# Layer norm of the fifth and ninth row tile moved out of the order of the copies; a group's output moved ahead of the newest tile's masks on VectorE

### What is the reference?

```python
xn = _layernorm(x, axis=-1)                     # x: (2, 8192, 2048)
q = (x @ Wq + bq).reshape(b, h, t, dh)          # x is xn here; h = 16, dh = 128
k = (x @ Wk + bk).reshape(b, t, h, dh).transpose(0, 2, 3, 1)
v = (x @ Wv + bv).reshape(b, t, h, dh).transpose(0, 2, 1, 3)
logits = jnp.einsum('bhtd,bhds->bhts', q, k) * scale
mask = jnp.triu(jnp.full((t, t), -jnp.inf, dtype=x.dtype), k=1)
weights = jax.nn.softmax(logits + mask, axis=-1)
out = jnp.einsum('bhts,bhsd->bhtd', weights, v)
...
x = x + (out @ Wo + bo) + ffn(xn)
```

### What was edited?

Tile 4's layer norm is done on VectorE after group 0 in place of behind the copies of sets 12 to 15, and tile 8's at the ninth V group of chunk 0 (group 40) in place of behind the copies of sets 28 to 31. ScalarE's part moves with them. The sets 16 to 31, which are spread over the K groups of chunk 0, now begin four groups later and are spread over ten groups. In the attention loop VectorE does `normalise` and `out_ev` before `mask(n)` in each round, where it did them after it.

```diff
--- before.py
+++ after.py
@@ -85,8 +85,10 @@
             ng = 4 * self.sub[c] if kind == "V" else 16
             self.grp0[kind, c] = len(self.groups)
 
+
+            late = 4 if (kind, c) == ("K", 0) else 0
             for i in range(ng):
-                lo, hi = (min(m, x * m // (ng - 2)) for x in (i, i + 1))
+                lo, hi = (min(m, max(0, x - late) * m // (ng - 2 - late)) for x in (i, i + 1))
                 self.groups.append((kind, c, i, range(first + lo, first + hi)))
         self.units = [(kind, c) for kind, c, *_ in units]
         self.npg = len(self.groups)
@@ -372,6 +374,9 @@
 
         LAG = 3
         TLAG = LAG + 1
+
+
+        LATE = {4: lambda P: 0, 8: lambda P: P.grp0["V", 0] + 8}
         NRT = 18
 
         def o_acc(s, b):
@@ -881,7 +886,8 @@
 
             def set_step(k):
                 tr_copy(k)
-                ln_step(k // 4 + 1, k % 4)
+                if k // 4 + 1 not in LATE:
+                    ln_step(k // 4 + 1, k % 4)
 
             def v_evict(n):
                 kind, c, i, sets = P.groups[n]
@@ -963,6 +969,10 @@
                     v_evict(n)
                 for k in sets:
                     set_step(k)
+                for t in (4, 8):
+                    if n == LATE[t](P):
+                        for q in range(4):
+                            ln_step(t, q)
                 if n == 3:
                     E.wait_ge(s_awe, 1)
                     E.tensor_scalar(aws[:], aws[:], 1.0, None, op0=ALU.add).then_inc(s_awv, 1)
@@ -1041,16 +1051,16 @@
 
             s_norm = s_ev = 0
             for n in range(P.ntl + TLAG + 2):
-                if n < P.ntl:
-                    h, G, i, ng = P.tl[n]
-                    if P.tiles[G][i][2]:
-                        mask(n)
                 if s_norm < P.ngrp and n == P.lastt[s_norm] + LAG:
                     normalise(s_norm)
                     s_norm += 1
                 if s_ev < P.ngrp - 1 and n == P.lastt[s_ev] + TLAG:
                     out_ev(s_ev)
                     s_ev += 1
+                if n < P.ntl:
+                    h, G, i, ng = P.tl[n]
+                    if P.tiles[G][i][2]:
+                        mask(n)
             for n in range(P.nout):
                 o_evict(n)
                 if n == 0:
@@ -1100,19 +1110,22 @@
                     in_=pf[n % 4][:, 0:w].rearrange("p (g r) -> p g r", r=8),
                     func=AF.Identity, bias=bqs[:, i:i + 1]).then_inc(s_aev, 1)
 
-            for t in range(5):
+            for t in range(4):
                 ln_rstd(t)
             for n, (kind, c, i, sets) in enumerate(P.groups):
                 if kind == "K":
                     k_evict(n)
                 elif kind == "Q":
                     q_evict(n)
+                for t in (4, 8):
+                    if n == LATE[t](P):
+                        ln_rstd(t)
                 if n == 3:
                     E.wait_ge(s_awm, 1)
                     E.activation(out=aws[:], in_=awp[0:1, 0:S], func=AF.Exp, scale=-1.0
                                  ).then_inc(s_awe, 1)
                 for k in sets:
-                    if k % 4 == 2 and k // 4 + 1 < P.nt:
+                    if k % 4 == 2 and k // 4 + 1 < P.nt and k // 4 + 1 not in LATE:
                         ln_rstd(k // 4 + 1)
                 if n == P.grp0["Q", P.nkv] + 4:
```

### What did one profiled run look like?

One profiled execution on the slowest core, in us unless ns is written; L12 is line 12 of the kernel. 1 busy time (PEld: TensorE's weight loads), 2 busy tenths in 40 slices (PEclk: granted clock), 3 DMA queues, 4 the chain that ended last, 5 costly groups with the idle time before them and its releaser, 6 DMA issues.

```text
span 3205.0 us, 57749 instructions; the slowest of 8 cores (3039.2 to 3205.0 us)
## 1 busy us (share of the span) xinstructions
PE 2980.9 (93%) x22960; PEld 1790.6 (56%) x23155; DVE 874.9 (27%) x2073; ACT 1135.4 (35%) x1151; POOL 61.3 (2%) x85
## 2 busy tenths in 40 slices
PE   4389999999999999999999989999999999999997
PEld 2134444444454444444478777777777774444443
DVE  3102322222215433311122222222222223333332
ACT  0010101101100222221288888888888880000000
POOL 1000000000000000000000000000000000000000
PEclk9799999999999999999999999999999999999999
DMA  9921322222472332329431112111121132544542
GB/s 158 159 81 40 93 80 60 79 80 53 111 146 60 102 89 61 65 73 257 147 102 55 55 55 94 55 55 55 56 93 56 55 122 83 192 165 143 164 146 91
DMA packets 178435, 311.49 MB, mean 97 GB/s; under 512 B 74435, under 2 KB 150756, under 8 KB 166244
## 3 DMA queue, kind: packets, MB, share of 16 engines
q1 hardware_dynamic: 131540, 237.13, 21.8%
q0 software_dynamic: 46608, 70.39, 14.3%
HBM read 259.91 MB, written 117.96 MB: 118 GB/s over the span
## 4 chain that ended last, share of the span: by engine, by line
PE 73%; ACT 15%; DMA 5%; issue 4%; DVE 2%; ACTq 0%; DVEq 0%; POOL 0%; POOLq 0%; SPq 0%
PE ps L703 25%; ACT mem L1138 15%; PE ps L826 13%; PE ps L695 13%; PE ps L765 6%; PE ps L787 5%; PE ps L822 3%; PE ps L747 3%; DMA mem<-xb 2%; DMA mem<-wk 2%; PE ps L653 2%; DMA mem<-wv 1%; DVE mem L1016 1%; PE ps L796 1%; DMA mem<-xo_scr 0%
## 5 line engine op out<-in xcount | busy, mean ns | idle before, releaser
L1138 ACT ACTIVATE mem<-ps 128x1536 bf16<-128x1536 f32 (+3 forms) x736 | 917.0, 1319 | 141.4 <-PE ps L765 137.5
L703 PE MATMUL ps<-mem 128*128 128x512 bf16 (+1 forms) x4013 | 879.2, 373 | 6.3 <-DVE mem L877 1.9
L703 PEld LDWEIGHTS ps<-mem 128*128 128x128 bf16 x4096 | 395.1, 98 | 424.1 <-issue 6.6
L787 PE MATMUL ps<-mem 128*128 128x129 bf16 x7936 | 576.0, 220 | 14.3 <-DVE mem L1025 13.6
L765 PE MATMUL ps<-mem 128*128 128x256 bf16 (+2 forms) x4096 | 558.0, 270 | 21.8 <-ACT mem L1138 17.9
L787 PEld LDWEIGHTS ps<-mem 128*128 128x128 bf16 x7936 | 505.4, 98 | 60.0 <-issue 22.8
L826 PE MATMUL ps<-mem 128*128 128x512 bf16 x1935 | 445.9, 379 | 2.6
L695 PE MATMUL ps<-mem 128*128 128x512 bf16 x1932 | 433.3, 379 | 2.8
L765 PEld LDWEIGHTS ps<-mem 128*128 128x128 bf16 x4096 | 337.7, 98 | 108.2 <-issue 43.2
L826 PEld LDWEIGHTS ps<-mem 128*128 128x128 bf16 x1984 | 194.2, 98 | 234.1
L695 PEld LDWEIGHTS ps<-mem 128*128 128x128 bf16 x1984 | 191.6, 98 | 220.3
(11 more groups left out here) (63 smaller groups left out, 827.4 us busy)
## 6 DMA issues: line engine op xcount, KB each, us to landing
mem<-xb SPq DMA_DIRECT2D x31, 1024.0 KB, 8.1
out<-mem SPq DMA_DIRECT2D x31, 1024.0 KB, 5.7
mem<-v_scr SPq DMA_DIRECT2D x16, 999.8 KB, 8.1
mem<-xb POOLq DMA_DIRECT2D x31, 512.0 KB, 5.8
mem<-xq POOLq DMA_DIRECT2D x31, 512.0 KB, 5.6
mem<-kt_scr SPq DMA_DIRECT2D x16, 992.0 KB, 5.0
mem<-qu_scr SPq DMA_DIRECT2D x16, 992.0 KB, 10.1
v_scr<-mem SPq DMA_DIRECT2D x28, 516.0 KB, 4.1
```

Source lines behind the costliest of these rows:

```text
L703: mm = E.matmul(pf[n % 4][:, 0: sub * 128], wblk(R0, i // 4)[:, dc * 512 + (i % 4) * 128: dc * 512 + (i % 4 + 1) * 128], xnt(b)[:, dc * CH ...
L787: mm = E.matmul(o_acc(s, q), ptp(n)[:, c0: c0 + 128], vth(P, h % 2)[:, k * 129:(k + 1) * 129], start=(k == 0 and q == 0), stop=(k == s0 + ...
L1138: E.activation(out=ptp(n)[:, 0:w], in_=scp(n)[:, 0:w], func=AF.Exp, bias=-C_SHIFT, scale=SCALE).then_inc(s_ex, 1)
```

### How long did it take before?

| what | value |
|---|---|
| median time, range of three runs | 3206.42 us, 3205.58 to 3211.88 |
| profiled execution: time, span | 3208.06 us, 3205.0 us (core 4) |
| spans of cores 0 to 3 | 3202.7, 3101.0, 3039.2, 3134.2 us |
| spans of cores 4 to 7 | 3205.0, 3099.5, 3039.6, 3131.9 us |
| TensorE busy | 2980.9 us (93%) |
| ScalarE busy | 1135.4 us (35%) |
| VectorE busy | 874.9 us (27%) |

### Faster or slower?

The edit saved 3.7% of the run time.

The changed kernel takes 0.963 of the time before (95% interval 0.9602 to 0.9658), which is 3088 us against 3206 us. Of its four executions two, 3258.42 and 3575.45 us, had a lower granted clock on one die, and the comparisons leave such executions out (further down also one of 3721.29 us of the kernel with the normalisation alone moved); the other two took 3088.46 and 3090.28 us. The profiled execution took 3088.46 us with a span of 3085.3 us on core 4. Cores 0 to 3 spanned 3084.3, 3037.4, 2982.4 and 3073.8 us; cores 4 to 7 3085.3, 3043.3, 2982.8 and 3074.9 us.

A forecast was written before the change was run, and what follows sets the result against it. TensorE was taken to bound core 4; 63 us at the front and 42 in attention sum to 105 us, from 3206 to about 3101 us, with 3084 to 3121 as the range.

The forecast's parts named there:

- The start: 60 us for tile 8: Start, core 4: with tile 8 out of the copies' order, the 18 K groups run on at once, minus 60 us.
- The risk named: Start: earlier stores crowd Wv and tile 8 loads, VectorE stalls V evictions, 60 us come back; near 3215 us, slower 0.02.
- The start: 3 us for tile 4: Start: TensorE begins up to some 15 us sooner, but the fourth Wk block's landing limits it; 3 us counted.
- Attention: 42 us: Attention, core 4: normalisation ahead of masks removes TensorE's 51 waits for it, 49.5 us; 42 us counted.
- the discount: Attention: ScalarE has nearly TensorE's pace, with 17.9 us of waits for it already, so only 42 of 49.5 us counted.
- The 13.6 us of waits for the bias step: Attention: TensorE's waits for the bias step, where short groups follow each other, stay at 13.6 us.
- The cores that set the time: Whole kernel: cores 3 and 7 gain only the front part, ending near 3070 us; cores 0 and 4 still set the time.

### Why was the prediction right, and which terms were off?

The prediction was 3101 us with a range of 3084 to 3121; by the ratio the kernel takes 3088 us, 13 us below the forecast and 4 us inside the range. It expected 105 us from two separate parts, 63 at the start and 42 in attention; the traces of core 4 show 64.6 and 54.8 us. The main cause is VectorE's program order: two operations that TensorE waited for stood behind operations whose inputs came much later. Of the 119.7 us that core 4 gained, 60.1 were TensorE's wait for a copy behind tile 8's statistics, and 47.8 its waits for normalisations behind masks. The Trainium skill states in "TensorE: Matmul & The Clock Gate", section "Architectural detail: the array is 16× 32×32, not 1× 128×128", that VectorE's queue is strictly first in, first out; the traces agree, with a copy ready at about 110 us that ran at 169.90, right behind the statistics of a tile whose load landed at 168.7.

**The start: 60 us for tile 8. Right.** TensorE's wait for the copy behind tile 8's statistics (60.13 us) is gone, the 18 K groups behind it run straight on, and V begins 64.6 us earlier. With tile 8's layer norm alone moved, V began at 172.3 us, against 235.2 before and 170.6 with the whole change, and the kernel took 3147 us; with both layer norms moved and attention as before it took 3145.55 us. The risk named, that tile 8's late load would stall VectorE again among the V groups, did not come: its issue slipped only from 140.35 to 143.84 us, and its statistics ran at 204.27 us without waiting. Nor did TensorE wait for a delayed mask on core 4.

**A term left out at the start: the clock behind a long wait.** The granted clock was 0.53 over the 60 us of idling, 0.50 in the 4 us behind it and 0.83 in the next 4 us, and then full; these are averages over stretches in which it stood at one or the other of TensorE's two levels, 1.2 and 2.4 GHz. The same 18 K groups took 64.57 us before and 62.32 us after, so the wait cost 2.3 us beyond its length. The prediction put this at nothing. With tile 8's layer norm alone moved, V began 62.9 us earlier, of which the wait and this term are 62.4. A cost of the same kind is new in the trace after: the K groups that follow waits of 4.19 and 5.51 us (for tile 4's norm and a Wk block) took 6.29 and 6.37 us, against 3.62 us for others, 5.4 us together:

```profile
62.13 0.58 PE L658 MATMUL ps<-ids,mem 128*128 128x128 bf16 x4 [4.19 <-DVE mem L857]
62.52 6.29 PE L708 MATMUL ps<-mem 128*128 128x512 bf16 x16
...
82.77 6.37 PE L708 MATMUL ps<-mem 128*128 128x512 bf16 x16 [5.51 <-DMA mem<-wk]
```

**The start: 3 us for tile 4. Not shown to be there, and the wrong block named.** TensorE starts its first group at 36.70 instead of 56.68 us, but nearly all of this is spent again, 11.3 us of it in waits for two Wk blocks (1.60 and 5.51 us) and for tile 4's norm (4.19 us). The prediction took the fourth Wk block as the gate; it was the third, which group 8 needs and which had landed at about 85 us before and at 82.77 after. With tile 4's layer norm alone moved, V began at 233.7 us, 1.5 us before its old start, and that is no more than executions differ among themselves (235.2, 233.4 and 231.6 us on core 4 in three kernels with the old front). The move has not been shown to be worth anything. That 63 us came so near to 64.6 is in part luck: the clock term that was left out stands where the 3 us were counted.

**Attention: 42 us. The mis-sized term.** The prediction counted 49.5 us of waits for the normalisation, took 48 cases where VectorE first waited for the exponential of a diagonal tile three tiles later, and discounted 7.5 us because ScalarE would become the limit. The mechanism is right. Before, on core 4:

```profile
2038.93 0.33 PE L787 MATMUL ps<-mem 128*128 128x129 bf16 x3
2040.79 0.23 DVE L1004 TENSOR_TENSOR mem<-mem,mks 128x128 bf16<-128x128 bf16 x1 [4.54 <-ACT mem L1138]
...
2041.49 0.56 DVE L1016 TENSOR_TENSOR mem<-ps,rcp 128x384 bf16<-128x384 f32 x1 [0.27 <-DVE rcp L1014]
```

The last P.V products of the group were done at about 2039.3 us, but VectorE was waiting for the exponential that the newest tile's mask (line 1004) needs, so the normalisation began at 2041.49, and the transposes at 2042.19 after a wait of 1.63 us. With the normalisation alone moved ahead of the masks the 49.5 us fell to 1.7, and attention took 1003.4 us. So 47.8 us of waits went where 42 were counted; the discount was wrong. TensorE's wait for the exponential is 17.9 us in 69 cases before and after, to the digit. ScalarE's idle time before the exponential fell from 141.4 to 88.0 us instead: a stall of TensorE was a stall of ScalarE too, so ScalarE's slack grew and shrank with it.

Two more terms were left out, 7.3 us of TensorE's busy time for the same matmuls. In the attention part of before, short stretches run at half the clock. Before, on core 4, behind the same wait:

```profile
2042.19 0.33 PE L796 MATMUL ps<-ids,mem 128*128 128x128 bf16 x3 [1.63 <-DVE mem L1016]
2042.36 1.39 PE L765 MATMUL ps<-mem 128*128 128x384 bf16 x6
2043.54 1.50 PE L787 MATMUL ps<-mem 128*128 128x129 bf16 x12
2044.84 1.33 PE L765 MATMUL ps<-mem 128*128 128x384 bf16 x6
```

and the granted clock of the same stretch (the number third from the end):

```profile
2042.00:2044.00 2.00, 1.81 (x14) 1.41 (x15) 0.73 (x4) 0.11 (x1) 0.00 (x0) 0.61 0.04 12
2044.00:2046.00 2.00, 2.00 (x17) 1.63 (x15) 0.00 (x0) 1.34 (x1) 0.00 (x0) 0.53 0.23 49
2046.00:2048.00 2.00, 1.78 (x23) 1.47 (x22) 0.07 (x1) 1.69 (x2) 0.00 (x0) 1.00 0.00 0
```

Six score matmuls took 1.39 us there and 0.82 us in other places. Core 4 before had two such dips, core 0 one, and core 4 of the run with only tile 8 moved none; with the old loop order in all three, attention took 1058.1, 1056.3 and 1054.6 us, about 1.8 us for a dip; core 4 of the kernel with both layer norms moved, with two dips, took 1058.8 us. With the normalisation ahead, no dip was found on cores 0 and 4 of the changed kernel, of the one with only the order changed and of the one with the normalisation alone moved. The other half of the 7.3 us is there without any dip: 968.35 us busy with the waits, 964.75 without, 3.6 us for 46 waits less, or 0.08 us each. Overlap lost at the edge of each wait would explain that. The Trainium skill says, in the same page's "Step-by-step: what each phase is for", that the drain of one matmul is hidden behind the filling of the next only in a stream of them; the sign here agrees, while the ends of matmuls in a trace are modelled, so this cause of the 0.08 us is argued and not shown. So 54.8 us is 47.8 of waits, 3.7 of clock, 3.6 of busy time that went with the waits, and 0.3 us the other way.

**The 13.6 us of waits for the bias step: stayed, as predicted** (13.5 us, 25 cases). Putting the bias step ahead of the masks had no effect of its own: attention took 1003.4 us with it behind them and 1003.3 with it ahead.

**The cores that set the time: right.** Cores 3 and 7 were expected near 3070 us and spanned 3073.8 and 3074.9; cores 0 and 4 still end last.

### What carries over to other kernels?

When a wait names an operation as its releaser, read what that operation itself stood behind on its engine: here a 0.4 us copy cost 60 us because the statistics of a tile not yet loaded were ahead of it, and a 0.6 us normalisation cost about 1 us in each of 46 places because a mask with three tiles of slack was ahead of it. On an engine that works in program order, put what another engine waits for ahead of what merely has slack. Don't discount such a gain because a second engine is nearly as busy, until you have seen whether that engine idles in the same waits; and where an early start is limited by loads, as here at the third Wk block, expect little of it: of 20 us at most about 2 reached the V groups.

### What did the runs show of the hardware?

With the old loop order, in the attention of six cores' traces (cores 0 and 4 of the kernel before, of the one with both layer norms moved and of the one with tile 8's alone), ten stretches of some 4 us ran at half the full clock (1.2 in place of 2.4 GHz). Each stood right behind a wait for the normalisation of 1.45 to 1.63 us; there were none to three on a core, at different times, and one cost about 1.8 us. But these six traces have 98 waits of 1.45 to 1.68 us in attention, and the other 88 were followed by no such stretch, so such a wait alone does not bring it; what else does is open. Waits of up to 0.95 us, all that is left in attention after the change, were followed by none on cores 0 and 4. At the start, waits of 4.19 and 5.51 us each made the 16 matmuls behind them take 6.3 to 6.4 us instead of 3.6, which cost 5.4 of the 20 us by which the first group had started earlier.
